# Out_proj in two column tiles, with the sum of squares joined by a product, in the norms of layers 0 to 2

**Profiler page.** How to read it: one execution, slowest core, us unless ns; L and a number is a source line. 1 busy time by engine, 2 the same in 40 slices (tenths; PEclk the granted TensorE clock), 3 DMA queues, 4 the chain that set the end, 5 groups by cost and what they waited for, 6 DMA issues and landing times.

```text
span 120.3 us, 2603 instructions; the slowest of 8 cores (119.3 to 120.3 us)
## 1 busy us (share of the span) xinstructions
PE 107.3 (89%) x908; PEld 80.0 (66%) x908; DVE 80.5 (67%) x220; ACT 69.7 (58%) x188; POOL 50.6 (42%) x67
## 2 busy tenths in 40 slices
PE   6989978988997898997989889798989999999960
PEld 2349857875886787596788669688854424747830
DVE  5727879973749997483999627699915589634121
ACT  0454789924679990658997076899413345428010
POOL 5002299874139981415998061799600000000000
PEclk9999999999999999999999999999999999999995
DMA  3899999100029999999999999999700000000000
GB/s 97 204 219 186 246 253 222 32 0 3 5 57 275 228 207 204 264 255 264 222 259 269 219 241 212 222 231 225 194 8 0 5 0 0 0 5 0 0 0 16
DMA packets 8068, 16.70 MB, mean 139 GB/s; under 512 B 1948, under 2 KB 4440, under 8 KB 8056
## 3 DMA queue, kind: packets, MB, share of 16 engines
q1 hardware_dynamic: 7112, 16.19, 58.0%
q10 hardware_dynamic: 944, 0.35, 1.4%
HBM read 16.49 MB, written 0.05 MB: 137 GB/s over the span
## 4 chain that ended last, share of the span: by engine, by line
PE 49%; issue 14%; POOL 12%; DVE 8%; ACT 7%; DMA 5%; ACTq 2%; POOLq 0%
PE psY L480 19%; PE psY L615 7%; DMA selc<-in_sel_dram 5%; DVE acc L819 5%; POOL dtA L1097 4%; PE psO L489 4%; POOL hs L1106 3%; PE psY L526 3%; POOL Bd L1089 3%; PE psB L595 2%; PE psC L595 2%; PE psC L375 2%; POOL xd L1133 2%; ACT dA L697 2%; PE psX L606 2%
## 5 line engine op out<-in xcount | busy, mean ns | idle before, releaser
L480 PE MATMUL psY<-hs,ident 128*128 128x192 f32 x128 | 23.2, 334 | 1.7 <-POOL hs L1106 1.6
L480 PEld LDWEIGHTS psY<-hs,ident 128*128 128x128 f32 x128 | 20.4, 189 | 4.0 <-POOL hs L1106 3.6
L1106 POOL TENSOR_TENSOR hs<-hs,Cb 128x384 f32<-128x384 f32 x20 | 19.5, 998 | 1.4 <-DVE hs L867 1.4
L691 ACT ACTIVATE dA<-dt,na_sb 128x60 f32<-128x60 f32 x72 | 17.7, 329 | 0.0
L1097 POOL TENSOR_TENSOR dtA<-dt,na_sb 128x384 f32<-128x384 f32 x20 | 16.7, 862 | 0.2
L526 PE MATMUL psY<-zeros 128*128 128x512 bf16 x35 | 10.8, 450 | 1.0 <-DVE zeros L927 1.0
L711 ACT ACTIVATE squares<-psO 64x192 f32<-64x192 f32 x4 | 1.3, 324 | 16.1 <-PE psO L489 16.1
L697 ACT ACTIVATE dA<-dtA 128x360 f32<-128x360 f32 x20 | 10.0, 502 | 0.4
L615 PE MATMUL psY<-wo_sb,hs 128*64 128x192 f32 x96 | 8.5, 329 | 0.0
L773 ACT ACTIVATE dA<-hb 128x384 f32<-128x384 f32 x8 | 4.1, 522 | 6.4 <-DVE hb L1008 6.2
L867 DVE TENSOR_TENSOR_SCAN hs<-dA,psX 128x384 f32<-128x384 f32 x8 | 7.5, 940 | 0.0
(11 more groups left out here) (173 smaller groups left out, 233.9 us busy)
## 6 DMA issues: line engine op xcount, KB each, us to landing
wo_sb<-in_wo_dram SPq DMA_DIRECT2D x8, 576.0 KB, 17.5
wia_sb<-in_wi_dram SPq DMA_DIRECT2D x8, 288.0 KB, 15.4
inw_sb<-in_in_w_dram SPq DMA_DIRECT2D x3, 576.0 KB, 5.9
bi_sb<-in_bi_dram SPq DMA_DIRECT2D x2, 768.0 KB
wib_sb<-in_wi_dram SPq DMA_DIRECT2D x16, 96.0 KB, 15.8
outw_sb<-in_out_w_dram SPq DMA_DIRECT2D x4, 288.0 KB, 5.1
xpw_sb<-in_xp_w_dram SPq DMA_DIRECT2D x4, 192.0 KB
wia_sb<-in_wi_dram SPq DMA_DIRECT2D x8, 96.0 KB, 15.4
```

The lines of the kernel that those rows point to most:

```text
L480: mm = pe.matmul(y_in, ident[:, :], by_state(unit(hs, i), i)[:, :, n, :], start=False, stop=last, skip_group_check=True)
L691: a = act.activation(seqs(by_state(unit(dA, i), i)[:, c, n, :])[:, :, 1:T], seqs(dt[:, c, :])[:, :, 1:T], ACT.Exp, scale=na_sb[:, l, c, U0 ...
L1106: pool.tensor_tensor(by_state(unit(hs, i), i), by_state(unit(hs, i), i), Cb[:, U0[i]:U0[i] + n, :].unsqueeze(1).to_broadcast([128, C, n, N ...
```

**Timings so far.**

| | us |
|---|---|
| median of 3 runs | 122.83 (122.32 to 123.12) |
| the profiled execution | 122.36 |
| its span, slowest core | 120.3 (cores 119.3 to 120.3) |
| PE busy | 107.3 (89%) |
| DVE busy | 80.5 (67%) |
| ACT busy | 69.7 (58%) |
| POOL busy | 50.6 (42%) |

**Reference program.**

```python
D_MODEL = 192; D_INNER = 384; L = 4           # 64 tokens on a core
y = y * jax.nn.silu(z)
h = jnp.einsum('bti,ei->bte', y, outw)        # out_proj, 384 -> 192
def _layernorm(x, g, b):
    mu = jnp.mean(x, axis=-1, keepdims=True)
    var = jnp.mean(jnp.square(x - mu), axis=-1, keepdims=True)
    return (x - mu) * jax.lax.rsqrt(var + LN_EPS) * g + b
x = _layernorm(h, ln_g[l], ln_b[l]) + residual
```

**Patch.** In layers 0 to 2 each product of out_proj is cut into two of 96 columns, which write partitions 0 to 63 and 64 to 127 of one bank. Square, the gain's copy and the multiplication by the gain then work on 128 partitions by 96 columns. Each token's sum of squares now stands in two halves on two partitions; a new product with a 128 x 128 matrix of ones at the pairs adds them and puts the sum on both partitions, in PSUM, from where Ln reads it. It comes on TensorE behind the residual and ahead of the fillers. The scaling product takes each half from its own 64 partitions. The gain rows are written to the two partition halves as well. Two set-up operations on VectorE are changed (the mask on 128 partitions) or new (the matrix of pairs). The last layer keeps its form, and the number of fillers is as before.

```diff
-                        mm = pe.matmul(psO[0:NTOK, 0:D], yg[:, c, :], outw_sb[:, l, c, :],
-                                       start=(c == 0), stop=(c == C - 1))
+                        if l == LAYERS - 1:
+                            mm = pe.matmul(psO[0:NTOK, 0:D], yg[:, c, :], outw_sb[:, l, c, :],
+                                           start=(c == 0), stop=(c == C - 1))
+                            continue
+                        for h in range(2):
+                            mm = pe.matmul(out_halves[h * NTOK:(h + 1) * NTOK, :], yg[:, c, :],
+                                           outw_sb[:, l, c, h * DK:(h + 1) * DK], start=(c == 0), stop=(c == C - 1),
+                                           skip_group_check=True)
                     mm.then_inc(out_mm, 1)
+                def square_sums(l):
+                    pe.wait_ge(ssq_done, l + 1)
+                    pe.wait_ge(misc_set, MISC)
+                    pe.matmul(ssq_in, pairs_sb[:, :], ssq[:, :], start=True, stop=True).then_inc(ssq_mm, 1)
...
-                        mm = pe.matmul(gain_in[:, k * DK:(k + 1) * DK], lngb_sb[:, l, k, 0:1].to_broadcast([DK, NTOK]),
-                                       ident[0:DK, 0:DK], start=True, stop=True)
+                        mm = pe.matmul(gain_in[k * NTOK:(k + 1) * NTOK, :], lngb_sb[:, l, k, 0:1].to_broadcast([DK, NTOK]),
+                                       ident[0:DK, 0:DK], start=True, stop=True, skip_group_check=True)
...
-                        pe.matmul(nT[k], cent[:, k * DK:(k + 1) * DK], rdiag[:, :], start=False, stop=True,
+                        rows = slice(k * NTOK, (k + 1) * NTOK)
+                        pe.matmul(nT[k], cent2[rows, :], rdiag[rows, :], start=False, stop=True,
                                   skip_group_check=True).then_inc(nT_mm, 1)
...
                         residual_in(l)
+                        square_sums(l)
                         keep_busy(BUSY["norm"][l])
...
+                        n, cols = (NTOK, D) if s == LAYERS - 1 else (128, DK)
                         act.wait_ge(out_mm, s + 1)
-                        act.activation(squares[:, :], psO[0:NTOK, 0:D], ACT.Square, accum_out=ssq[:, :]).then_inc(ssq_done, 1)
-                        act.wait_ge(ssq_done, s + 1)
-                        act.activation(lnv[:, :], ssq[:, :], ACT.Ln, scale=scale / D, bias=eps).then_inc(lnv_done, 1)
+                        act.activation(squares[0:n, 0:cols], psO[0:n, 0:cols], ACT.Square, accum_out=ssq[0:n, :]).then_inc(ssq_done, 1)
+                        if s == LAYERS - 1:
+                            act.wait_ge(ssq_done, s + 1)
+                        else:
+                            act.wait_ge(ssq_mm, s + 1)
+                        act.activation(lnv[0:n, :], ssq[0:n, :] if s == LAYERS - 1 else ssq_in, ACT.Ln, scale=scale / D,
+                                       bias=eps).then_inc(lnv_done, 1)
...
-                    act.activation(rdiag[:, :], dmask[:, :], ACT.Exp, scale=lnv[:, :]).then_inc(rdiag_done, 1)
+                    act.activation(rdiag[0:n, :], dmask[0:n, :], ACT.Exp, scale=lnv[0:n, :]).then_inc(rdiag_done, 1)
...
-                    dve.tensor_tensor(cent[:, :], psO[0:NTOK, 0:D], (gtok_sb if last else gain_sb)[:, :], ALU.mult).then_inc(cent_done, 1)
+                    if last:
+                        dve.tensor_tensor(cent[:, :], psO[0:NTOK, 0:D], gtok_sb[:, :], ALU.mult).then_inc(cent_done, 1)
+                        return
+                    dve.tensor_tensor(cent2[:, :], out_halves, gain_sb[:, :], ALU.mult).then_inc(cent_done, 1)
...
+                dve.wait_ge(ident2_set, 2)
+                dve.tensor_scalar(dmask[:, :], ident2[:, :], -0.5 - OFF_DIAGONAL, OFF_DIAGONAL, ALU.mult,
+                                  ALU.add).then_inc(misc_set, 1)
+                dve.tensor_copy(pairs_sb[:, :].rearrange("p (o n) -> p o n", o=2),
+                                ident2[:, :].unsqueeze(1).to_broadcast([128, 2, NTOK])).then_inc(misc_set, 1)
```

More of the change, by code:

```diff
@@ L131, in tower_program @@
         gtok_sb = sb("gtok_sb", [NTOK, D])
-        gain_sb = sb("gain_sb", [NTOK, D])
+        gain_sb = sb("gain_sb", [128, DK])
+        pairs_sb = sb("pairs_sb", [128, 128])
         mask_sb = sb("mask_sb", [128, 2], u32)
@@ L148, in tower_program @@
         eps_col = sb("eps_col", [128, 1])
-        veps_col = sb("veps_col", [NTOK, 1])
-        dmask = sb("dmask", [NTOK, NTOK])
+        veps_col = sb("veps_col", [128, 1])
+        dmask = sb("dmask", [128, NTOK])
         xT = sb("xT", [DK, LAYERS, 2, PAD])
@@ L180, in tower_program @@
         wsum, wmean = sb("wsum", [128, C]), sb("wmean", [128, C])
-        squares, ssq = sb("squares", [NTOK, D]), sb("ssq", [NTOK, 1])
+        squares, ssq = sb("squares", [128, D]), sb("ssq", [128, 1])
         mv = sb("mv", [NTOK, 2])
-        lnv = sb("lnv", [NTOK, 1])
+        lnv = sb("lnv", [128, 1])
         rstd = sb("rstd", [NTOK, 1])
-        rdiag = sb("rdiag", [NTOK, NTOK])
+        rdiag = sb("rdiag", [128, NTOK])
         cent = sb("cent", [NTOK, D])
+        cent2 = sb("cent2", [128, DK])
         xtok = sb("xtok", [NTOK, D])
@@ L230, in tower_program @@
         dt_in = psX2[:, 0:C * PAD].rearrange("p (c n) -> p c n", c=C)[:, :, 0:NTOK]
-        gain_in = psY[0:NTOK, 0:D]
+        gain_in = psY[:, 0:DK]
+        out_halves = psO[:, 0:DK]
+        ssq_in = psC[:, 0, 0:1]
         y_in = psY[:, 0:CT].rearrange("p (c n) -> p c n", c=C)
@@ L264, in tower_program @@
         ld_exp = [sem(f"ld_exp{p}") for p in range(PAIRS)]
-        zeros_set, dtw_zero, low_set, pads_set, misc_set, mask_set, dA_zero = sem("zeros_set"), sem("dtw_zero"), sem("low_set"), sem("pads_set"), sem("misc_set"), sem("mask_set"), sem("dA_zero")
+        zeros_set, dtw_zero, low_set, pads_set, misc_set, mask_set, ident2_set, dA_zero = sem("zeros_set"), sem("dtw_zero"), sem("low_set"), sem("pads_set"), sem("misc_set"), sem("mask_set"), sem("ident2_set"), sem("dA_zero")
         sel_done, acap_done, ea_done, na_done = sem("sel_done"), sem("acap_done"), sem("ea_done"), sem("na_done")
@@ L281, in tower_program @@
         gain_mm, gain_done = sem("gain_mm"), sem("gain_done")
-        out_mm, bst_done, mv_done = sem("out_mm"), sem("bst_done"), sem("mv_done")
+        out_mm, ssq_mm, bst_done, mv_done = sem("out_mm"), sem("ssq_mm"), sem("bst_done"), sem("mv_done")
         lnv_done, rstd_done, rdiag_done, nT_mm = sem("lnv_done"), sem("rstd_done"), sem("rdiag_done"), sem("nT_mm")
@@ L297, in tower_program @@
         dsum_done, y2_mm, fin_done, out_done = sem("dsum_done"), sem("y2_mm"), sem("fin_done"), sem("out_done")
-        MISC = 6
+        MISC = 5
         LDLAY, LDFFN, LDEXP = 16 * 3, 16 * 6, 16 * 10
@@ L569, in _ @@
                 pe.wait_ge(rdiag_done, LAYERS)
-                pe.matmul(psO[:, 256:256 + NTOK], hcent[:, 0:DA], rdiag[:, :], start=True, stop=True)
+                pe.matmul(psO[:, 256:256 + NTOK], hcent[:, 0:DA], rdiag[0:NTOK, :], start=True, stop=True)
                 pe.wait_ge(h_done, 2)
-                pe.matmul(psO[:, 256 + NTOK:256 + 2 * NTOK], hcent[:, DA:D + DB], rdiag[:, :], start=True,
+                pe.matmul(psO[:, 256 + NTOK:256 + 2 * NTOK], hcent[:, DA:D + DB], rdiag[0:NTOK, :], start=True,
                           stop=True).then_inc(hT_mm, 1)
@@ L709, in log_variance @@
                     if s < LAYERS:
+                        n, cols = (NTOK, D) if s == LAYERS - 1 else (128, DK)
                         act.wait_ge(out_mm, s + 1)
-                        act.activation(squares[:, :], psO[0:NTOK, 0:D], ACT.Square, accum_out=ssq[:, :]).then_inc(ssq_done, 1)
-                        act.wait_ge(ssq_done, s + 1)
-                        act.activation(lnv[:, :], ssq[:, :], ACT.Ln, scale=scale / D, bias=eps).then_inc(lnv_done, 1)
+                        act.activation(squares[0:n, 0:cols], psO[0:n, 0:cols], ACT.Square, accum_out=ssq[0:n, :]).then_inc(ssq_done, 1)
[5 more added lines that the diff above has]
+                                       bias=eps).then_inc(lnv_done, 1)
                         return
                     act.wait_ge(mv_done, stat(s))
-                    act.activation(lnv[:, :], mv[:, 1:2], ACT.Ln, scale=scale, bias=eps).then_inc(lnv_done, 1)
+                    act.activation(lnv[0:NTOK, :], mv[:, 1:2], ACT.Ln, scale=scale, bias=eps).then_inc(lnv_done, 1)
                 def norm_diag(l):
-                    log_variance(l, VAR_SCALE, veps_col[:, :])
+                    n = 128 if l < LAYERS - 1 else NTOK
+                    log_variance(l, VAR_SCALE, veps_col[0:n, :])
                     act.wait_ge(lnv_done, l + 1)
-                    act.activation(rdiag[:, :], dmask[:, :], ACT.Exp, scale=lnv[:, :]).then_inc(rdiag_done, 1)
+                    act.activation(rdiag[0:n, :], dmask[0:n, :], ACT.Exp, scale=lnv[0:n, :]).then_inc(rdiag_done, 1)
                 def norm_scale(s):
@@ L727, in norm_scale @@
                     act.wait_ge(lnv_done, s + 1)
```

(8 more changed lines are left out.)

**Forecast.** The prediction took each layer as a serial chain, with the norm a piece of it in three changed layers. ScalarE's chain grows 0.1 to 0.2 us a layer; 3 x 0.15, about 0.4 us, gives 123.2 us, range 122.2 to 124.2.

**Effect.** Run time went up by 0.76%.

| | before | changed |
|---|---|---|
| median, 14 runs each | 122.78 us (122.30 to 123.21) | 123.50 us (123.13 to 124.67) |
| ratio, 95% interval | | 1.0076 (1.0048 to 1.0103) |
| the profiled execution | 122.36 us | 123.14 us |
| spans of its cores | 119.3 to 120.3 us | seven cores 118.9 to 119.5 us, core 2 121.0 us |
| mean granted clock | 0.990 to 1.000 | seven cores 0.989 to 1.000, core 2 0.978 |

What follows compares the result with a forecast made beforehand.

Steps and rivals of the forecast that it cites:

- the chain of each norm to grow by 0.15 us: Norms of layers 0 to 2: ScalarE's chain grows by 0.1 to 0.2 us a layer, summed as 3 x 0.15.
- Out_proj from 1.16 to 0.88 us: Out_proj in layers 0 to 2: twelve matmuls take 0.88 us like the transposes of u, not 1.16, saving 0.28.
- Square saves 0.03 us: Square in the norm: halving its 192 columns saves only about 0.03 us, judged from 0.32 us and Ln's 0.29.
- The crossing to TensorE and back adds 0.48 us net: Between Square's sum and Ln: crossing and one-column product take 0.48 to 0.57 us, less 0.04 replaced, about 0.48.
- The queue on TensorE ends level with ScalarE: Behind the new product: fillers and gain rows take about as long as Ln and Exp, so TensorE ends almost level.
- The set-up beside longer waits: Set-up operations and the gain's multiplication: they run beside longer waits; no time was added for them.

**Why the time came out as predicted, and for another reason.**

The prediction was 0.4 us more than before, and 0.7 us more was measured (ratio 1.0076). Direction and size class were right, but the reason given was not: it expected the chain of each norm to grow by 0.15 us, and the chain shrank by 0.11. That the number came near is luck: a chain forecast too long made up for a fall of the clock that was not forecast at all.

**Main cause of the outcome.** On one to five of the eight cores in each of the 14 runs the granted TensorE clock falls to half (1.2 GHz), in the traces early in in_proj of layer 1, behind the norm of layer 0. In the trace the clock was 0.50 from about 30.5 to 33.9 us on the core that ended last. That core took 21.52 us from the Square of layer 0 to that of layer 1, where cores at full clock took 20.24: 1.28 us lost once. The shorter chain gives back 0.33 us (20.25 instead of 20.36 us a layer, three times). 1.28 less 0.33 is 0.95 us on such a core, and 0.7 us was measured; the starts of the cores differ by up to 0.9 us, so a core that falls is not always the one that would have ended last. Ten later runs of the same kernel show both cases: two runs in which no core fell took 122.34 and 122.59 us, below the 122.77 of the kernel before beside them, and seven with one to three fallen cores 123.19 to 123.80 us (ratio over these nine 1.0033).

**Why the clock falls.** TensorE does less in that norm. Ahead of the fall it waits 0.41 us for the gated product, then works 0.72 us on out_proj instead of 1.16, then waits 0.31 us for Square, then shows 0.38 us as busy on the product that joins the half sums, which streams one column, and waits 0.37 us for the copies ahead of in_proj. The kernel before had waits of 0.41, 0.28 and 0.23 us there, so the waits alone grew by only 0.17 us. One filler put into the 0.31 us wait of the changed kernel gave a ratio to the kernel before of 0.995, where the changed kernel had 1.0076 at first and 1.0033 in the later runs, and in its ten runs no core of 80 fell. The kernel with the filler and the changed kernel were not run side by side. Removing both fillers of layer 0 from the kernel before, with nothing of the new form in it, brought low clocks to 12 of 56 cores and a ratio of 1.008; a core of its trace lost 1.27 us at the same place. With only one of them removed 2 of 72 cores had a low clock (ratio 0.998), against 1 of 192 with both in place beside it. With the one-column product left out and the column tiles kept, no core of 32 fell, and the kernel took 121.46 us (ratio 0.985). By the Trainium skill (TensorE: Matmul & The Clock Gate, Part 1: The HAM clock gate) the gate follows how busy TensorE has recently been, and the moment at which it looks is not tied to the kernel, so that equal runs differ. The runs agree: from run to run of the same program different cores fell, one to five of eight in the first fourteen runs and none to three in the ten later ones. How far the one-column product counts as work was not isolated: without it TensorE still waited 0.41, 0.37 and 0.37 us in that norm, as long as with it, and no core fell, but the stretch was 0.4 us shorter too.

**Why layer 0 alone.** Square began 0.39 us after the end of out_proj there, against 0.10 us in layer 1, and TensorE waited 0.31 us for it. In layer 1 the product for the sums followed the residual after 0.01 us, and no trace has a fall there. That the late Square is what singles out layer 0 is read from the traces and was not tested by itself. What delays Square in layer 0 is not shown; the delay stood in the kernel before as well (28.28 to 28.66 us).

**Step by step:**

- *Out_proj from 1.16 to 0.88 us.* Mis-sized: it took 0.72 us. The row it was taken from, twelve instructions in two column tiles, had 128 columns each, and these have 96; I used its 0.88 us unscaled. With the last instruction's 0.27 us (the median of these transposes) taken off, its eleven steps were 0.055 us each, and three quarters of that over eleven steps plus 0.27 gives 0.73. This term alone, 0.16 us a layer, turns the forecast of +0.15 us to about 0.
- *Square saves 0.03 us.* Mis-sized: 0.32 went to 0.25 us. The single-column Ln (0.29 us) was a poor floor for another function.
- *The crossing to TensorE and back adds 0.48 us net.* Close: from the start of Square's accumulator read to Ln there are now 0.67 us (28.10 to 28.77) against 0.23 before (49.24 to 49.47), 0.44 more. Without the product a layer was 0.40 us shorter.
- *The queue on TensorE ends level with ScalarE.* Right: in layer 1 the scaling product follows the gain rows by 0.06 us, and TensorE's queue, not Exp, sets its start. From out_proj's end to the scaling product it grew from 1.39 us (48.92 to 50.31) to 1.70 (47.22 to 48.92). The terms of layer 1 are thus -0.44, +0.31 and +0.02 behind, together -0.11 us.
- *The set-up beside longer waits.* Nothing contradicts it: the first convolution began at 9.60 to 10.49 us, before at 9.74 to 10.73.
- *What was left out.* The clock was at no point in the argument, so a loss of 1.28 us on the cores that fall stood at nothing, although the fillers, whose only work is to keep TensorE busy, were in the code, and the change put an empty wait ahead of them. The two misses had opposite signs, and the clock hid the one in the chain.

**To carry to other kernels.**

When a change shortens TensorE's work or puts a wait into a stretch that is padded with fillers, price the granted clock as a term of its own, and look at all cores: the time of eight cores is set by the one that falls. Try a filler in the new wait; here the two fillers behind it did not prevent the fall, and one in it left the layer as long as it was (20.25 us) and turned +0.3 to +0.8% into -0.5%. Compare the length of a layer between two equal instructions, not the spans of two profiles, where the starts of the cores differ by more than the effect.

**What was not expected of the hardware.**

- The clock fell though the longest single wait of TensorE ahead of the fall was 0.41 us in the changed kernel (0.72 us in the kernel before without fillers in that norm). Nor does the sum of the waits tell which form falls: it was 1.09 us in the changed kernel, where 33 of 112 cores fell, and 1.15 us both without the joining product (none of 32) and in the kernel before with one filler removed (2 of 72).
- A fall cost 1.28 us (core 2 of the changed kernel) and 1.27 us (core 3 of the kernel before without fillers in that norm); on core 7 of the latter a longer fall cost 2.86 us (Square at 28.55 and 51.77 us).
- Six matmuls of 192 columns took 1.16 us, and twelve of 96 columns with the same weights 0.72 us in alternating column tiles and still only 0.90 us ordered by tile. Cutting the products in two brought 0.26 of the 0.44 us by itself, the alternation 0.18.
